# Retention keys left at their own length, with the inverse lengths applied by token to the values

**Profiler page.** One profiled execution on the slowest core, in us unless ns is written; L12 is line 12 of the kernel. 1 busy time (PEld: TensorE's weight loads), 2 busy tenths in 40 slices (PEclk: granted clock), 3 DMA queues, 4 the chain that ended last, 5 costly groups with the idle time before them and its releaser, 6 DMA issues.

```text
span 2256.3 us, 35340 instructions
## 1 busy us (share of the span) xinstructions
PE 1912.8 (85%) x12022; PEld 1293.6 (57%) x12022; DVE 1357.7 (60%) x4960; ACT 1044.8 (46%) x2490; POOL 319.3 (14%) x455
## 2 busy tenths in 40 slices
PE   6887777787778799999999888888899954999888
PEld 4464566666666566886555776555454542973333
DVE  3777888888888644676333485542121431569886
ACT  2433555665566423333444223454344313437667
POOL 0001000000000000330000002003126023406642
PEclk9999666667676568898999657998999967988989
DMA  2001100000000000000001100003013200635662
GB/s 111 1 13 36 32 22 22 19 19 25 19 19 19 34 1 1 2 3 2 0 1 75 40 1 1 1 15 97 13 12 50 89 14 30 113 69 91 98 103 40
DMA packets 93282, 76.09 MB, mean 34 GB/s; under 512 B 22320, under 2 KB 85168, under 8 KB 92336
## 3 DMA queue, kind: packets, MB, share of 16 engines
q1 hardware_dynamic: 85424, 65.31, 12.8%
q0 software_dynamic: 7680, 8.53, 2.0%
HBM read 48.86 MB, written 23.51 MB: 32 GB/s over the span
## 4 chain that ended last, share of the span: by engine, by line
PE 56%; DVE 23%; ACT 6%; DMA 4%; issue 4%; SPq 3%; another core or an unknown queue 1%; POOL 1%; DVEq 0%; PEld 0%; PEldq 0%; ACTq 0%; POOLq 0%
PE ps L204 52%; DVE sm L225 8%; ACT big L213 3%; DVE mw L225 3%; DMA d_pt<-big 3%; DVE big L217 2%; PE ps L208 2%; PE ps L2465 2%; SPq L2552 1%; DVE big L231 1%; DVE tmp L221 1%; ACT sm L213 1%; SPq L866 1%; DVE big L225 1%
## 5 line engine op out<-in xcount | busy, mean ns | idle before, releaser
L213 ACT ACTIVATE tmp<-ps,bi 128x512 f32<-128x512 f32 (+1 forms) x226 | 153.9, 684 | 200.8 <-PE ps L204 189.3
L204 PE MATMUL ps<-big,mw 128*128 128x512 f32 (+3 forms) x476 | 236.3, 593 | 11.6 <-DVEq L252 5.6
L213 ACT ACTIVATE sm<-sm 128x1 f32<-128x1 f32 x512 | 174.4, 341 | 106.6 <-DVE sm L225 96.0
L204 PE MATMUL ps<-ke,big 32*128 32x128 f32 (+2 forms) x1632 | 154.0, 296 | 62.3 <-ACT big L212 61.8
L204 PE MATMUL ps<-big,co 128*128 128x256 f32 (+1 forms) x360 | 180.5, 636 | 27.9 <-DMA bi<-bia 12.2
L213 ACT ACTIVATE big<-ps,co 128x512 f32<-128x512 f32 (+1 forms) x296 | 174.5, 648 | 61.3 <-PE ps L204 58.2
L204 PEld LDWEIGHTS ps<-ke,big 32*128 32x128 f32 (+2 forms) x1632 | 132.3, 195 | 87.4 <-ACT big L212 72.0
L231 DVE TENSOR_REDUCE big<-ps 128x2 f32<-128x512 f32 x256 | 161.2, 675 | 21.0 <-PE ps L204 20.7
L204 PE MATMUL ps<-ke 48*128 48x256 bf16 (+4 forms) x638 | 127.5, 315 | 34.7 <-DVE big L217 16.7
L204 PE MATMUL ps<-big,tmp 128*32 128x256 f32 (+2 forms) x1180 | 137.5, 424 | 22.9 <-DVE tmp L221 17.6
L217 POOL TENSOR_TENSOR big<-big,co 128x512 f32<-128x512 f32 x32 | 40.1, 1274 | 765.6 <-ACT big L212 765.6
(11 more groups left out here) (254 smaller groups left out, 3834.5 us busy)
## 6 DMA issues: line engine op xcount, KB each, us to landing
mw<-d_tab SPq DMA_DIRECT2D x32, 328.0 KB, 3.4
mw<-m SPq DMA_DIRECT2D x2, 4096.0 KB, 12.7
d_pt<-big SPq DMA_DIRECT2D x32, 192.0 KB
ke<-d_pt SPq DMA_DIRECT2D x72, 64.0 KB
big<-d_pt SPq DMA_DIRECT2D x72, 64.0 KB
mw<-d_pt SPq DMA_DIRECT2D x48, 64.0 KB
d_xs<-big SPq DMA_DIRECT2D x1, 2560.0 KB, 15.3
big<-d_xs SPq DMA_DIRECT2D x5, 512.0 KB, 6.4
```

The lines of the kernel that those rows point to most:

```text
L204: return e.matmul(out, lhsT, rhs, start=start, stop=stop)
L213: return e.activation(out, in_, f, bias=K("zero")[0:out.shape[0], :] if bias is None else bias, scale=scale, **kw)
```

**Old kernel.**

- time, median of 3 runs: 2216.85 us (2211.02 to 2219.46)
- span of the profiled execution: 2256.3 us
- its own time: none is given beside its span
- instructions: 35340
- busy: PE / weight loads / DVE / ACT / POOL: 85% / 57% / 60% / 46% / 14%
- mean granted TensorE clock: 0.821
- first stage concerned: from 852.1 to 900.3 us of the span
- retention: from 900.3 us on; its blocks go on past 1030 us

**Computes.**

```python
q = l2_normalize(xn @ qw.T)          # x / maximum(norm(x), 1e-12), by token
k = l2_normalize(xn @ kw.T)
v = xn @ vw.T
...
sim = jnp.einsum('bhnd,bhmd->bhnm', qh, kh) * scale
sim = sim * dmask[None]              # gamma ** (n - m) where n >= m, else 0
yh = jnp.einsum('bhnm,bhmd->bhnd', sim, vh)
```

**Patch.** Only queries are normalised in the first stage. The sums, square roots, maxima and reciprocals of the key units stay, but their results go into 32 new columns `RKEY`, four per token tile, which outlive the stage. PE no longer spreads key lengths, DVE no longer has a normalising product for keys. The sums of key units go to banks 5 and 6, and wait for the square root of two key units before. In the retention, ACT's one copy of the values (128x256) becomes two activations (128x128 each) that multiply each token's values by that token's inverse key length, a scale per partition.

```diff
-        qk_ps, qk_cols, qk_bc = signals("tensor", 16, 16, 16)
+        qk_ps, qk_cols, qk_bc = signals("tensor", 16, 16, 8)
         qk_sq, qk_len = signals("scalar", 16, 16)
-        qk_max, qk_rcp, qk_dec, qk_norm = signals("vector", 16, 16, 16, 16)
+        qk_max, qk_rcp, qk_dec, qk_norm = signals("vector", 16, 16, 16, 8)
         NU = 2 * NT
+        RKEY = small(32)
+
+        def qk_len_of(u):
+            return RKEY[:, 4 * (u // 2):4 * (u // 2) + 4] if u % 2 else rst(u // 2)
...
-                if s > 1:
+                if s > 1 and s % 2 == 0:
                     u = s - 2
                     e.wait_ge(*qk_rcp(u + 1))
                     for j in range(4):
-                        p = mm(e, PS[:, 3 + u % 2, 128 * j:128 * j + 128], rst(u)[:, j:j + 1].broadcast_to((128, 128)), K("ident"))
+                        p = mm(e, PS[:, 3 + u // 2 % 2, 128 * j:128 * j + 128], qk_len_of(u)[:, j:j + 1].broadcast_to((128, 128)), K("ident"))
                     p.then_inc(qk_bc.sem, 1)
                 if 0 < s <= NU:
                     u = s - 1
+                    o = PS[:, 5 + u // 2 % 2, 0:4] if u % 2 else PS[:, 3 + u // 2 % 2, 0:4]
                     e.wait_ge(*qk_sq(u + 1))
-                    if u > 1:
-                        e.wait_ge(*qk_norm(u - 1))
+                    if u > 3:
+                        if u % 2:
+                            e.wait_ge(*qk_len(u - 3))
+                        else:
+                            e.wait_ge(*qk_norm(u // 2 - 1))
                     for j in range(4):
-                        p = mm(e, PS[:, 3 + u % 2, j:j + 1], TMP[:, u % 3, 128 * j:128 * j + 128], K("one", 0, 1))
+                        p = mm(e, o[:, j:j + 1], TMP[:, u % 3, 128 * j:128 * j + 128], K("one", 0, 1))
                     p.then_inc(qk_cols.sem, 1)
...
-                    act(e, rst(u), PS[:, 3 + u % 2, 0:4], ACT.Sqrt).then_inc(qk_len.sem, 1)
+                    act(e, qk_len_of(u), o, ACT.Sqrt).then_inc(qk_len.sem, 1)
...
+                    r = qk_len_of(u)
                     e.wait_ge(*qk_len(u + 1))
-                    ts(e, rst(u), rst(u), 1e-12, None, MX).then_inc(qk_max.sem, 1)
+                    ts(e, r, r, 1e-12, None, MX).then_inc(qk_max.sem, 1)
                     e.wait_ge(*qk_max(u + 1))
-                    e.reciprocal(rst(u), rst(u)).then_inc(qk_rcp.sem, 1)
-                if s > 1:
+                    e.reciprocal(r, r).then_inc(qk_rcp.sem, 1)
+                if s > 1 and s % 2 == 0:
                     u = s - 2
-                    x = (KF if u % 2 else QF)[:, sl(u // 2)]
+                    x = QF[:, sl(u // 2)]
                     e.wait_ge(*qk_dec(u + 1))
-                    e.wait_ge(*qk_bc(u + 1))
-                    tt(e, x, x, PS[:, 3 + u % 2, :], MU).then_inc(qk_norm.sem, 1)
+                    e.wait_ge(*qk_bc(u // 2 + 1))
+                    tt(e, x, x, PS[:, 3 + u // 2 % 2, :], MU).then_inc(qk_norm.sem, 1)
...
-        re_vc, re_kc, re_yc, re_km = signals("scalar", 16, 16, 16, 64)
+        re_vc, re_kc, re_yc, re_km = signals("scalar", 32, 16, 16, 64)
...
-                    act(e, VTK[i], PS[:, 4, 0:256].rearrange("p (a n) -> p a n", a=2), ACT.Copy).then_inc(re_vc.sem, 1)
+                    for a in range(2):
+                        act(e, VTK[i][:, a, :], PS[:, 4, 128 * a:128 * a + 128], ACT.Identity,
+                            scale=RKEY[:, 2 * n + 2 + a:2 * n + 3 + a]).then_inc(re_vc.sem, 1)
                     act(e, KT_[i], PS[:, 4, 256:384], ACT.Copy).then_inc(re_kc.sem, 1)
```

**After the run.** Change in run time: -0.52%.

The changed kernel took 2202.38 us (median of 6 runs, 2192.31 to 2205.53) beside 2215.36 us for the kernel before: a ratio of 0.9948, 95% interval [0.9928, 0.9968]. Two later comparisons, with twelve runs each, gave 0.9966 [0.9943, 0.9989] and 0.9953 [0.9927, 0.9979]. In microseconds these ratios make a gain of 11.5, 7.5 and 10.4, where 5.8 was forecast; the ratio is not the quotient of the two medians, which lie 13.0, 7.1 and 9.9 us apart. The profiled execution of the changed kernel has a span of 2199.8 us and 2201.73 us as its own time.

The account below looks back on a forecast made before the run. PE was taken to bound retention, with PE's order and the ACT-DVE loop nearly tied in the query-key stage. Body -4.2, tail -2.1 and copies +0.5 gave -5.8 us from 2216.85: 2211.0 us, range 2203 to 2219.

Parts of the forecast that it names:

- The body: Query-key stage's steady steps: without key spreading a pair falls from 5.43 to 4.74 us, six pairs saving 4.2 us.
- PE alone: Rival for the query-key stage: DVE's order does not bind, a pair takes 4.48 us, total 2209.4 us; chance 0.17.
- PE idle 0.2 to 0.3 us before each spreading: Sign of being right, in the query-key stage: PE waits that long before spreading, released by the reciprocal.
- The edit does not do what it says: Rival: ACT and DVE close the loop anyway, pairs stay 5.43 us, only the tail gains; 2215.2 us, chance 0.10.
- The tail: From the query-key stage's last product to retention's first ACT: 8.38 us falls to 6.25, 2.1 us off.
- The copies: Retention's two scaled ACT activations replacing one copy: 0.5 us added in the first block, hidden in the 15 others.
- the cover: In retention's later blocks, PE takes the key-value product 2.9 us later, hiding longer copies; without it 7.5 us.
- The clock in the body: Query-key stage: PE some 95% occupied despite 0.26 us waits a pair, so granted clock expected at 1.00.
- the slower rival: Query-key stage falls partly to 1.2 GHz, such pairs taking 7.03 us; total 2224.9 us, chance 0.05.
- The clock at the head of retention: The drop to 1.2 GHz at the query-key stage's end recurs; its shifted end moves time up to 3.5 us.
- some 7 us sooner or later: Assumed shift in where retention's stretch at 1.2 GHz ends, worth up to 3.5 us either way.
- about 5 either way: Whole program's uncertainty: 4 us from the scatter of three runs and 3.5 from the clock, as independent terms.

Follow-up runs that it names:

- new order: Changed kernel, with DVE doing the query unit's maximum and reciprocal ahead of the key's decay product in odd steps; 0.9961 [0.9936, 0.9987] to the kernel before.
- change, again: The changed kernel, unedited, run and profiled a second time against the kernel before; ratio 0.9966 [0.9943, 0.9989].
- change, first profile: The profiled execution of the changed kernel from its first comparison with the kernel before; span 2199.8 us, own time 2201.73 us.

**Why the prediction was right or wrong.**

**The body.** Odd steps lose the spreading and a pair then waits for DVE's order, 4.74 us: it was 4.76, with the spreading 2.96 us after the key's product, as worked out. The kernel with the new order gave the 4.47 that the rival "PE alone" had for its pair (4.48), and so shows the cause as well as the size. The sign "PE idle 0.2 to 0.3 us before each spreading" is not to be seen on PE's own rows; it is the 0.30 us by which its weight loads wait longer.

**"The edit does not do what it says"** fell with the pair of 4.76, and with the pair of 5.43 when the spreading was put back.

**The tail** was to be 6.25 us and was 6.29.

**The copies** were to cost 0.5 us at the first block and nothing after it. The wait grew by 0.42 us (2.97 against 2.55), and blocks stayed 7.87 us apart. Eight copies in place of two left the cover intact.

**The clock in the body** stayed at 1.00 once it was up (the window from 847 to 883 us), as the row of the opening stage suggested, so the slower rival did not come about. The Trainium skill, "TensorE: Matmul & The Clock Gate", section "A second HAM failure mode: psum-queue depth-cycling", would have let it swing there, since the pairs idle PE briefly and cycle through banks; no run here shows that. With a wait of 0.3 us a pair the window says 1.00.

**The clock at the head of retention** was to fall again, and its length to move the time by up to 3.5 us. It fell, and the lengths moved retention by 3.0 us between 133.8 (0.95) and 136.8 (0.93) in the changed kernel, and by another 4.1 to 140.9 (0.90) with the new order on DVE. The "some 7 us sooner or later" of the prediction had no row behind it; in the runs the stretch at 1.2 GHz lasted 13.7, 20.5 and 27.3 us in these three.

**The sum** was -5.8 us: -4.0 in the body (6 x (5.43 - 4.76)), -2.1 in the tail and +0.4 for the copies were found, -5.7. The stages did what was worked out for them. The time went down by 7.5 to 11.5, and the rest is not accounted for. The term that was too small is the scatter of the whole program: "about 5 either way" was taken from three runs and from the clock at one place. The stretches that the change does not touch differ by 7 us ahead of it and by 16 us in the last stage between executions of the changed kernel, and the 35 runs of the kernel before in the second comparison reach from 2204.84 to 2228.69. The first median, 2202.38, lies just under the range's lower end of 2203 (0.9948 of the 2216.85 from which the forecast started is 2205.3); the repeats, 2208.79 and 2204.95, lie inside. With so much scatter, that a time falls inside says little for the mechanism; the stage's own rows do. Which side of 0.5% the change falls on cannot be said: 0.9948, 0.9966 and 0.9953 lie on both.

**What to carry to other kernels.**

When work is taken from the engine that bounds a stage, replay the new order on the others: here the maximum came to stand behind a product that it had never met in the steady state, and 0.3 of the 0.96 us per pair were lost until two DVE operations were exchanged. A gain of 6 us in 2200 is seen far better in the stage's own window, at a like granted clock, than in the time, where untouched stages move by more. And look at what the end of a stage does to the clock of the next: four products that nobody needs kept retention at 2.4 GHz and shortened it by 3.6 us or more, although its worth in time is not shown for them alone.

**What the runs showed of the hardware.**

After the clock had fallen around the end of the query-key stage, PE was busy by its records for most of the stretch at 1.2 GHz, and yet the stretch was of very different length: 11.02 of 13.65 us were busy in one execution (change, again), 17.56 of 20.49 in another (change, first profile) and 25.17 of 27.31 in a third (new order), with the same code in retention. Also not expected: the fall came although no wait of PE before it was long. In the changed kernel it came at 883.9 us; the longest wait up to there was the 1.07 us before the last spreading, as the bracket shows, and the 1.41 us up to retention (the row at 885.39, above) began with the fall.

```profile
882.04 1.16 PE L204 MATMUL ps<-co,sm 128*128 128x128 f32 x8 [1.07 <-DVE sm L1195]
```

What PE did around that wait were matmuls of one column and a single spreading. Spare products of 512 columns, placed there and in the first wait of retention, held the clock.
